# Two of the x blocks of an attention kernel laid out by columns from memory instead of turned by TensorE

**Trace summary.** The page is one execution under the profiler, slowest core; times in us unless marked ns, Lnnn a source line. Parts: engine busy times, 40 slices in busy tenths (PEclk is TensorE's granted clock), DMA queues, the critical chain, the costliest instruction groups (busy, mean ns, idle before and its releaser), DMA issues.

```text
span 1068.8 us, 15857 instructions
## 1 busy us (share of the span) xinstructions
PE 1062.7 (99%) x5876; PEld 903.7 (85%) x5876; DVE 785.8 (74%) x1356; ACT 535.6 (50%) x1036; POOL 239.2 (22%) x195
## 2 busy tenths in 40 slices
PE   8999999999999999999999999999999999999999
PEld 7888888888888888888888888888888888888887
DVE  7877766777666767877967776577776676787994
ACT  5744545355453645546654553546354364555520
POOL 2440504023040502215152130404012050401200
DMA  6530302012020211012441020202102030110222
GB/s 227 178 118 1 109 1 59 29 36 72 7 82 0 69 39 49 21 65 84 178 167 41 30 79 1 88 0 69 39 11 78 0 108 0 51 50 1 79 99 99
DMA packets 45831, 67.17 MB, mean 63 GB/s; under 512 B 4064, under 2 KB 18144, under 8 KB 45792
## 3 DMA queue, kind: packets, MB, share of 16 engines
q1 hardware_dynamic: 45792, 66.64, 18.7%
HBM read 60.34 MB, written 6.29 MB: 62 GB/s over the span
## 4 chain that ended last, share of the span: by engine, by line
PE 98%; DMA 1%; ACT 0%; SPq 0%; issue 0%; DVE 0%
PE ps L961 86%; PE ps L1033 6%; PE ps L1044 5%; PE ps L972 1%; DMA wo_stage<-ctxT 1%; ACT xT_hi L436 0%; SPq L240 0%; SPq L244 0%; PE ps L1007 0%; PE ps L1001 0%; PE ps L1004 0%; ACT wq_hi L436 0%; ACT cT_hi L436 0%; SPq L243 0%; DVE acc L898 0%
## 5 line engine op out<-in xcount | busy, mean ns | idle before, releaser
L341 POOL TENSOR_TENSOR wo_lo<-wo_stage,wo_hi 128x512 fp32r<-128x512 f32 x64 | 80.8, 1295 | 606.7 <-ACT wo_hi L436 606.7
L961 PE MATMUL ps<-xT_hi,wq_hi 128*128 128x512 f32 x508 | 201.3, 396 | 0.0
L961 PE MATMUL ps<-wo_hi,o_hi 128*128 128x512 f32 x512 | 200.3, 391 | 0.0
L961 PE MATMUL ps<-wo_lo,o_hi 128*128 128x512 f32 x512 | 199.6, 390 | 0.0
L961 PE MATMUL ps<-wo_hi,o_lo 128*128 128x512 f32 x512 | 199.3, 389 | 0.0
L961 PE MATMUL ps<-xT_lo,wq_hi 128*128 128x512 f32 x508 | 198.0, 390 | 0.0
L961 PE MATMUL ps<-xT_hi,wq_lo 128*128 128x512 f32 x508 | 197.6, 389 | 0.0
L672 DVE SCALAR_TENSOR_TENSOR q_lo<-ps,bias_now,q_hi 128x512 fp32r<-128x512 f32 x128 | 92.8, 748 | 88.9 <-ACT q_hi L436 88.9
L748 DVE TENSOR_TENSOR scoresT<-ps,scoresT 64x512 f32<-64x512 f32 x128 | 88.0, 688 | 88.4 <-ACT scoresT L436 85.9
L436 ACT ACTIVATE q_hi<-ps,bias_now 128x512 fp32r<-128x512 f32 x128 | 85.0, 691 | 89.3 <-PE ps L961 86.7
L961 PEld LDWEIGHTS ps<-xT_hi,wq_hi 128*128 128x128 f32 x508 | 95.3, 188 | 23.2
(11 more groups left out here) (112 smaller groups left out, 2011.2 us busy)
## 6 DMA issues: line engine op xcount, KB each, us to landing
wo_stage<-wo SPq DMA_DIRECT2D x16, 1024.0 KB, 5.4
wq_stage<-wq SPq DMA_DIRECT2D x15, 1024.0 KB, 5.5
scoresT<-wkv SPq DMA_DIRECT2D x16, 256.0 KB, 2.8
probs<-wkv SPq DMA_DIRECT2D x8, 512.0 KB, 3.4
acc<-x SPq DMA_DIRECT2D x4, 1024.0 KB, 6.1
x_stage<-x SPq DMA_DIRECT2D x3, 1024.0 KB, 6.6
wo_stage<-ctxT SPq DMA_DIRECT2D x8, 256.0 KB, 5.4
ctx_stage<-ctxT SPq DMA_DIRECT2D x8, 256.0 KB, 4.0
```

What stands on the lines that cost most here:

```text
L341: return nc.gpsimd.tensor_tensor(lo, stage, f32(hi), ALU.subtract)
L961: mm = nc.tensor.matmul(o, a, b, start=(3 * n + i == 0), stop=(3 * n + i == last))
```

**Old kernel.**

- time, median of 3 runs: 1070.26 us (1069.9 to 1070.68)
- the profiled execution: 1070.56 us, span 1068.8 us
- granted TensorE clock: 1.000
- busy share: TensorE, VectorE, ScalarE, GpSimd: 99%, 74%, 50%, 22%
- chain that ended last: share of TensorE: 98%
- VectorE busy in the stretch 499 to 532 us: 31.39 us of 33.00
- GpSimd's stretches near the change: 452.92 to 455.46, 460.95 to 463.49, 512.34 to 514.90, 520.81 to 523.36 us
- SyncE, last issues ahead of the second load of x_stage: 482.09 to 482.99 us

**Computes.**

```python
def _layernorm(x, axis=-1, eps=1e-05):
    m = jnp.mean(x, axis=axis, keepdims=True)
    v = jnp.var(x, axis=axis, keepdims=True)
    return (x - m) / jnp.sqrt(v + eps)

def _L0_xattn_ref(query, kv, Wq, bq, Wkv, bkv, Wo, bo):
    ...
    q = (query @ Wq + bq).reshape(B, L, NKV, G, HDIM)
    k_, v_ = jnp.split(kv @ Wkv + bkv, 2, axis=-1)
    ...
    scores = jnp.einsum('blkgd,bmkd->bkglm', q, k) * scale
    attn = jax.nn.softmax(scores, axis=-1)
    o = jnp.einsum('bkglm,bmkd->blkgd', attn, v).reshape(B, L, NHEAD * HDIM)
    return o @ Wo + bo

x = x + _L0_xattn_ref(_layernorm(x, axis=-1), ctx_4096, ...)
x = x + _L0_ffn_ref(_layernorm(x, axis=-1), L0_ffn_W, L0_ffn_mask)
```

**Patch.** Blocks 2 and 3 are no longer turned. They are read twice: by rows (each partition four consecutive rows) for the statistics, and then from x_cols, a transposed copy of x that is one more input, into the same x_stage with the features on the partitions. The mean and the reciprocal root of each token, which now vary along the free dimension, are written to 8 KB of the output in memory and read back broadcast to all 128 partitions, into wq_stage, which must be free for that. VectorE subtracts and multiplies by them, eight passes of 128x512 a block; ScalarE and VectorE then make the high and low parts from SBUF instead of PSUM. The work of block 3 moves: its statistics go from the last step of the half to the one before. The order of SyncE's loads changes with it.

```diff
@@ -55,6 +55,8 @@
     SCALE = float(HD) ** -0.5
     FFN_ORDER = [0, 2, 1, 3]
     STAGED = [0, 1, 2, 3, 4, 6]
+    TURNED = [0, 1, 4, 5, 6, 7]
+    BY_COLUMNS = [2, 3]
     assert HD == P and HALVES == 2 and NG == 2 and NT == 4 and KT == 4 and GQ == 4 and D == GQ * HD
 
     with ExitStack() as ctx:
...
@@ -111,6 +113,8 @@
             sb(n, [P, 32]) for n in ("row_max", "far_max", "full_max", "row_sum", "far_sum", "full_sum", "row_inv")]
         stats = sb("stats", [P, NT, 6])
         moments = sb("moments", [P, NT, 2])
+        scale_now = sb("scale_now", [P, 2, NT])
+        scale_rows = wq_stage[:, 0:2, :]
         var, root, guess, square, rstd = [
             sb(n, [P, NT]) for n in ("var", "root", "guess", "square", "rstd")]
 
...
@@ -201,6 +209,13 @@
 
             u = FFN_ORDER[r - 4]
             return wo_stage[:, :, :] if u < NG else acc_group(u - NG)
+
+        def scales_kept(r):
+
+            return out[3 * GT + 2 * (r - 2):3 * GT + 2 * (r - 2) + 2, :]
+
+        def turn_of(r):
+            return TURNED.index(r)
 
         def place(r):
             return r % 2
@@ -254,12 +269,28 @@
 
             def load_x(r):
 
-                if r < 6:
+                if r < 3:
                     sp.wait_ge(xT_mm, r * NT)
+                elif r < 6:
+                    sp.wait_ge(xT_ready, r * NT)
                 else:
                     sp.wait_ge(q23_ready, 2 * NKV + 1)
-                source = x_groups[r] if r < 4 else out_groups[FFN_ORDER[r - 4]]
+                source = x_groups[r] if r < 2 else x_rows_of[r] if r < 4 else out_groups[FFN_ORDER[r - 4]]
                 sp.dma_start(normed_x(r)[:, :, :], source).then_inc(x_loaded, 16)
+
+            def load_cols(r):
+
+                sp.wait_ge(stats_done, r + 1)
+                sp.dma_start(x_stage[:, :, :], x_cols_of[r]).then_inc(cols_loaded, 16)
+
+            def spread_scales(r, wq_used):
+
+                sp.wait_ge(scale_set, 2 * (r - 1))
+                sp.dma_start(scales_kept(r).rearrange("a (p n) -> p a n", n=NT), scale_now[:, :, :]).then_inc(scale_kept, 16)
+                sp.wait_ge(scale_kept, 16 * (r - 1))
+                sp.wait_ge(q23_ready, wq_used)
+                sp.dma_start(scale_rows.rearrange("p a t -> p (a t)"),
+                             scales_kept(r).rearrange("(o a) d -> o (a d)", o=1).broadcast_to([P, 2 * D])).then_inc(scale_spread, 16)
 
             def load_ctx(r, tiles=range(KT)):
                 for k in tiles:
@@ -292,13 +323,20 @@
                 load_wo(p * 2, 0)
                 load_qkv(p * 2 + 1, 0)
                 load_wo(p * 2 + 1, 0)
-            load_ctx(2)
+            load_ctx(2, (0, 1))
+            load_cols(2)
+            spread_scales(2, NKV)
+            load_ctx(2, (2, 3))
+            sp.wait_ge(xn_done, 3 * NT)
             load_qkv(0, 1, 0)
             load_ctx(3, (0, 1))
             load_x(3)
+            load_cols(3)
+            spread_scales(3, NKV + 1)
             load_ctx(3, (2, 3))
             load_wo(0, 1)
             load_acc(2)
+            sp.wait_ge(xn_done, 4 * NT)
             load_qkv(1, 1)
             load_acc(3)
             load_x(4)
@@ -412,7 +450,6 @@
             wo_parts(NKV - 1)
             wk_part(NKV)
             wv_part(NKV // 2)
-            pool.wait_ge(xn_done, 3 * NT)
             q01_part(NKV)
             q23_part(NKV)
             ctx_parts(3)
@@ -481,10 +518,16 @@
 
             def xT_hi_parts(r, tiles=range(NT)):
                 for j in tiles:
-                    act.wait_ge(xT_mm, r * NT + (j + 1))
+                    act.wait_ge(xT_mm, turn_of(r) * NT + (j + 1))
                     t = place(r) * NT + j
                     copy(xT_hi[:, :, t * P:(t + 1) * P],
                          bank(x_banks(r)[j]).rearrange("p (k t) -> p k t", k=KT)).then_inc(xT_hi_done, 1)
+
+            def cols_hi_parts(r, tiles):
+
+                for k in tiles:
+                    act.wait_ge(xn_done, r * NT + (k + 1))
+                    copy(xT_hi[:, k, place(r) * GT:(place(r) + 1) * GT], x_stage[:, k, :]).then_inc(xT_hi_done, 1)
 
             def k_hi_part(S, G, n):
                 act.wait_ge(k_mm, S + 1)
@@ -548,7 +591,7 @@
                     copy(o_hi[:, 2 * r:2 * r + 2, :, b, :].rearrange("p t h l -> p (t h) l"),
                          bank(B_O[i]).rearrange("p (x l) -> p x l", l=L), v_bias[:, :]).then_inc(o_hi_done, 1)
 
-            def step(pair, c, refill=None, new_ctx=None, root_of=None, late_root_of=None):
+            def step(pair, c, refill=None, new_ctx=None, late_root_of=None, cols=None):
                 S, G, n = pair * 4 + c, pair * 2 + c // 2, c % 2
                 turning = refill is not None
                 next_qkv = n == 0
@@ -571,12 +614,12 @@
                     wk_hi_part(G + 1)
                 if c == 2 and next_kv:
                     wv_hi_part(pair + 1)
-                if root_of is not None:
-                    roots(root_of)
                 if next_qkv:
                     q01_hi_part(G + 1)
                 if next_kv:
                     q23_hi_part(G + 1)
+                if cols is not None:
+                    cols_hi_parts(cols, (0, 1))
                 if new_ctx is not None:
                     ctx_hi_parts(new_ctx, (2, 3))
                 if c == 3:
@@ -589,6 +632,8 @@
                 if c == 0:
                     v_hi_part(pair * 2 + 1, 1, 1)
                 low_scores_out(S + 1, 1)
+                if cols == 3:
+                    cols_hi_parts(3, (2, 3))
                 if late_root_of is not None:
                     roots(late_root_of)
                 if refill == 2 * HALVES:
@@ -597,13 +642,13 @@
                     swap_max(S + 1)
                     xT_hi_parts(refill, (2, 3))
                 else:
-                    if turning:
-                        xT_hi_parts(refill)
                     if next_kv:
                         bias_part(G + 1)
                     swap_max(S + 1)
                 exps(S + 1, 0)
                 exps(S + 1, 1)
+                if cols == 2:
+                    cols_hi_parts(2, (2, 3))
                 swap_sum(S + 1)
                 if refill != 2 * HALVES:
                     pT_hi_part(S + 1, 0)
@@ -657,10 +702,13 @@
                     for c in range(4):
                         step(p, c)
                 step(p0 + 3, 0, late_root_of=2 * half + 2)
-                step(p0 + 3, 1, new_ctx=2 if half == 0 else None)
-                step(p0 + 3, 2, refill=2 * half + 2)
                 if half == 0:
-                    step(p0 + 3, 3, refill=3, new_ctx=3, root_of=3)
+                    step(p0 + 3, 1, new_ctx=2, cols=2)
+                    step(p0 + 3, 2, late_root_of=3)
+                    step(p0 + 3, 3, new_ctx=3, cols=3)
+                else:
+                    step(p0 + 3, 1)
+                    step(p0 + 3, 2, refill=2 * HALVES)
             last_step(HALVES * STEPS - 1)
 
         @block.vector
@@ -694,12 +742,9 @@
                 dve.wait_ge(aggr_done, r + 1)
                 nc.vector.tensor_scalar(var[:, :], moments[:, :, 1], EPS, None, ALU.add).then_inc(var_done, 1)
 
-            def normed(r):
-
+            def scales(r):
 
                 dve.wait_ge(root_done, r + 1)
-                if r not in STAGED:
-                    dve.wait_ge(xT_mm, (5 if r == 5 else 6) * NT)
                 nc.vector.reciprocal(guess[:, :], root[:, :]).then_inc(newton, 1)
                 dve.wait_ge(newton, r * 4 + 1)
                 nc.vector.tensor_tensor(square[:, :], guess[:, :], guess[:, :], ALU.mult).then_inc(newton, 1)
@@ -708,11 +753,42 @@
                 dve.wait_ge(newton, r * 4 + 3)
                 nc.vector.tensor_scalar(square[:, :], square[:, :], -0.5, 1.5, ALU.mult, ALU.add).then_inc(newton, 1)
                 dve.wait_ge(newton, r * 4 + 4)
-                nc.vector.tensor_tensor(rstd[:, :], guess[:, :], square[:, :], ALU.mult).then_inc(rstd_done, 1)
-                dve.wait_ge(rstd_done, r + 1)
+                if r in BY_COLUMNS:
+                    if r == 3:
+                        dve.wait_ge(scale_kept, 16)
+                    nc.vector.tensor_scalar(scale_now[:, 0, :], moments[:, :, 0], 1.0, None, ALU.mult).then_inc(scale_set, 1)
+                    nc.vector.tensor_tensor(scale_now[:, 1, :], guess[:, :], square[:, :], ALU.mult).then_inc(scale_set, 1)
+                else:
+                    nc.vector.tensor_tensor(rstd[:, :], guess[:, :], square[:, :], ALU.mult).then_inc(rstd_done, 1)
+
+            def normed(r):
+
+
+                if r not in STAGED:
+                    dve.wait_ge(xT_mm, turn_of(r) * NT if r == 5 else (turn_of(r) - 1) * NT)
+                scales(r)
+                dve.wait_ge(rstd_done, turn_of(r) + 1)
                 for j in range(NT):
                     nc.vector.tensor_scalar(normed_x(r)[:, j, :], norm_input(r)[:, j, :], moments[:, j, 0:1],
                                             rstd[:, j:j + 1], ALU.subtract, ALU.mult).then_inc(xn_done, 1)
+
```

(67 more changed lines are left out.)

**Effect.** The edit hardly moved the run time (-0.27%).

The changed kernel takes 1067.62 us (median of 9 runs, 1066.93 to 1068.48) against 1070.68 us before (median of 9, 1069.9 to 1071.53): ratio 0.9973, 95% interval 0.9965 to 0.9982. It is 3.1 us faster. Its profiled span is 1066.0 us, that of before 1068.8 us.

A forecast was written before the change was run, and what follows sets the result against it. The prediction took TensorE to bound the two changed steps: -3.5 us for the transposes, +0.7 and +0.3 us for two waits, together -2.5 us, giving 1067.8 us, range 1066.4 to 1069.8.

The forecast's parts named there:

- The transposes' price: Two main-loop steps near mid-span: 32 TensorE transposes go, four groups of eight at 0.87 us, 3.5 us saved, all on the path.
- The trip through memory: Block 2's scales, ready near 441 us, needed near 454; a broadcast load landed in 6.6 us, so the trip fits.
- A wait of 0.7 us at the first output product: Near 459.46 us, where TensorE projects: one VectorE pass held up beside GpSimd costs a stall of about 0.7 us.
- the slack, put at 0.5 us: Ahead of VectorE's first two o_lo, due before 459.46 us: four passes use 2.4 us against 1.6 idle, leaving 0.5 us.
- A loss of 0.3 us by the late load of block 3's rows: Next step: block 3's statistics must begin near 489.5 us, its load leaves only near 483; perhaps 0.3 us lost.

The follow-up runs named there:

- the later 1070.36 us: The kernel before, unchanged, measured again in later runs beside the follow-up experiments: 1070.36 us (median of 29).

**Why the prediction was right in its sum, and where its parts were wrong.**

The main cause: TensorE bounds the kernel, and 32 transposes were taken out of its stream, worth 3.64 us there (1.82 us for the sixteen of a block, where no wait hid a part); 1.07 us came back where TensorE newly waits for GpSimd and VectorE. With 24 of these 32 transposes taken out of the kernel before and nothing else changed it took 1067.85 us instead of 1070.36. With 32 idle ones put back into the changed kernel it took 1071.24 us. Between the same instructions of TensorE the changed kernel is 2.56 us shorter; the medians, 1067.62 against 1070.68 us, say 3.1 with an interval of 1.9 to 3.7, and against the later 1070.36 us 2.7.

**The transposes' price, 0.87 us for a group of eight, 3.5 us in all: right, a little low (0.91 and 3.64).** It was read from the distance between TensorE's starts around a turn and not from the duration of a transpose. A transpose has a duration of 0.27 us in the trace, and 32 of them would be 8.7 us; eight take 0.79 us of the stream, and the products behind them start a little slower: the twelve behind the first group took 2.85 us (495.90 to 498.75) where twelve take 2.72 elsewhere (502.36 to 505.08). The Trainium skill, page "TensorE: Matmul & The Clock Gate", Part 4: PE-mode transpose, has about 275 ns for a transpose of a bf16 tile in one kernel's context. These are fp32, and this trace agrees for the duration (270 to 273 ns), while one costs the stream 0.105 us by the kernel with 24 fewer, and 0.114 us with all 32 and what is slow behind them.

**The trip through memory, expected to fit: right.** The store of the means and roots left at 440.13 us, the spread load at 443.36 and landed within 3.9 us; the passes that need it began at 453.56. VectorE waited for neither.

**A wait of 0.7 us at the first output product, because a pass ahead of o_lo would be held up by GpSimd: wrong in its result, right in its mechanism.** One pass was held up, by 1.05 us (2.33 us for two, 1.28 for the next two). But the passes started at 453.56, earlier than estimated: 0.46 us earlier than VectorE would have come to them in the kernel before (454.23 us, in whose profile everything there lies 0.21 us later). VectorE had lost its four normalizing passes, 1.92 us, in the step before, and came to the second query copy as soon as ScalarE had made it. And the 0.22 us in which VectorE had stood idle ahead of o_lo in the kernel before took up a part of the rest. The first two o_lo ended near 459.05 us (457.69 plus two of 0.68), just ahead of TensorE's product at 459.26, and no wait can be seen there. The step that failed is the slack, put at 0.5 us: it was counted from the end of VectorE's work before the change, without what the change itself took away from VectorE upstream. It took a delay of 1.05 us with 0.2 us left.

The Trainium skill, page "SBUF — State Buffer", section "SBUF: two separate sides", has the port that VectorE and GpSimd share as an exclusive lock for the whole instruction, which a VectorE operation with two SBUF inputs takes against a GpSimd one that reads SBUF. The trace agrees: GpSimd's context pass began at 453.46 us and ended at 454.75, and the VectorE pass issued behind it came 1.05 us late, near that end, while o_lo and q_lo, with one operand in PSUM, ran at their 0.7 us beside GpSimd at 483 to 487 us.

**A loss of 0.3 us by the late load of block 3's rows: right in place, too small.** It was 0.79 us. The load landed 0.92 us after VectorE was ready; the variance operation behind it, beside GpSimd, took 1.06 us instead of 0.17, for which the prediction had no term in this step; and the scores began at 494.04 us instead of 492.63. TensorE had about 1 us of slack there in the kernel before and used it up. With the row load issued ahead of two context loads it landed 4.9 us after its issue instead of 7.4, the 0.79 us were gone and the kernel took 1066.68 us, although the variance operation still took 0.81 us. Whether taking off the variance operation's delay alone would have been enough was not tried; by the times it would. With the statistics put behind the scores the waits went too, but TensorE then waited 0.5 us for the probabilities and the kernel took 1067.77 us: behind the scores these 3 us of VectorE's work are not free, ahead of them they are if their load is in time.

**Not seen at all: 0.22 us at the output product of 487.7 us.** The first row is of the kernel before, the others of the changed one; the last is the wait of TensorE's weight loads (us in total, times, longest):

```profile
482.34 5.05 POOL L341 TENSOR_TENSOR wo_lo<-wo_stage,wo_hi 128x512 fp32r<-128x512 f32 x4 [18.85 <-ACT wo_hi L436]
482.20 5.41 POOL L379 TENSOR_TENSOR wo_lo<-wo_stage,wo_hi 128x512 fp32r<-128x512 f32 x4 [16.33 <-ACT wo_hi L473]
487.66 0.50 PE L1046 MATMUL ps<-wo_hi,o_hi 128*128 128x512 f32 x1
PEld ps L1046 <- POOL wo_lo L379: 0.4, 1, 0.4
```

GpSimd's four passes that make wo_lo took 5.41 us instead of 5.05, all of it in the first (1.64 for 1.29), and ended at 487.61 us instead of 487.39. TensorE, whose weight load now waits for them, lost 0.11 us before its first matmul there and 0.11 behind it. VectorE's two passes for the low parts of block 2 at 481.40 read two SBUF operands and overlap GpSimd's start at 482.20. That they held it up fits the times but is not shown. The loss is the same in all four kernels with the change and absent in the kernel before with fewer transposes. With some 0.05 us more in small shifts it makes the 0.28 us that this part of the step lost.

So the sum of the prediction, 3.5 less 1.0, came near 3.64 less 1.07. The 3.5 was worked out; that the 1.0 came so near was luck: its larger part, 0.7 us, was not lost at all, the 0.3 us were 0.79, and 0.28 us were lost where nothing was expected.

**What to carry to other kernels.**

Price a short TensorE instruction inside a full stream by the distance between the starts around it, not by its duration: here 0.1 us against 0.27. When work is moved from the bounding engine to engines with idle time, list for each later handover the end of the producer and the start of the consumer, and move both by what the change takes away as well as by what it adds. A load that must wait for its buffer should be the first of those that could go at that moment: here the load left at the same moment but landed in 4.9 us instead of 7.4, and the kernel gained 0.8 us.

**What the runs showed of the hardware.**

- GpSimd and VectorE were slowed beside each other in both directions. A VectorE pass of 0.67 us with both operands in SBUF came 1.05 to 1.20 us late beside GpSimd (453.56, 512.98 and 520.44 us), and a GpSimd pass of 1.29 us took 2.83 us at 461.78 us, beside four such VectorE passes from 460.98 to 463.46.
- A VectorE operation of 128x4 elements with all its operands in SBUF took 0.81 to 1.23 us beside a GpSimd pass instead of 0.17, more than a full pass of 128x512 (0.67 us) alone. VectorE's operations with an operand in PSUM did not slow down, and neither did its statistics of SBUF data: four took 2.47 us beside GpSimd and 2.46 us without.
- A load of 512 KB, 4 KB of memory spread to all 128 partitions, landed in 3.6 to 3.9 us, about as fast as 512 KB of distinct weights (3.3 us, median); the 4 KB store in pieces of 16 bytes ahead of it took 2.6 and 3.2 us.
- A 1 MB load landed 7.4 us after its issue with two loads of 256 KB issued just ahead of it, and 4.9 us after it with these two issued behind it.
- The head of the kernel varies: TensorE reached the same instruction near the start of the loop at 108.45 to 109.58 us in six profiles of kernels that are the same up to there, while the 347.03 us from there to one near 456.6 us repeated within 0.01 us. A difference of half a microsecond between spans is read better between two instructions of the bounding engine than from the spans.
